# Sixteen heads on one core: value products in bursts of eight, a third place for probabilities, and another order over a batch's 64 steps

### What is the reference?

```python
# third layer: x = x + attention(layernorm(x), ctx)
Q = _split_heads(query @ W_q.T + b_q)      # 8 batches, 16 heads, 512 x 16
K = _split_heads(key @ W_k.T + b_k)
V = _split_heads(value @ W_v.T + b_v)
scores = jnp.einsum('bhqd,bhkd->bhqk', Q, K) / jnp.sqrt(jnp.float32(D_K))
probs = jax.nn.softmax(scores, axis=-1)
attn = jnp.einsum('bhqk,bhkd->bhqd', probs, V)
return attn.transpose(0, 2, 1, 3).reshape(B, S, D_MODEL) @ W_o.T + b_o
# fourth layer: x = x + recurrence(layernorm(x)); a step takes one batch of 512 rows
def step(c, xt):
    ft = jax.nn.sigmoid(xt @ wf.T + c @ uf.T + bf)
    it = jax.nn.sigmoid(xt @ wi.T + c @ ui.T + bi)
    gt = jnp.tanh(xt @ wc.T + c @ uc.T + bc)
    return (ft * c + it * gt, None)
c_final, _ = lax.scan(step, c0, x)
h = jnp.tanh(jnp.einsum('tbi,oi->tbo', x, wo) + c_final @ uo.T + bo)
```

### What does the change do?

Value products now come in bursts of eight matmuls, two key tiles at a time, after every eighth step. Probabilities get a third place, which lies in the part of the last projection's buffer that belongs to batches 6 and 7. The maxima are turned by a product with an identity of the one-pass type instead of a transpose. The gate f shares its buffer with g. Small constants are loaded later, and the steps of a batch's remaining work stand in another order.

```diff
-SHARED = {6: ("T3", 1), 8: ("M1", 0), 11: ("A1", 1), 22: ("M2", 0), 30: ("T0", 0), 34: ("X0", 1), 36: ("X1", 1),
-          40: ("M3", 0), 43: ("T1", 0), 47: ("A0", 0), 52: ("T2", 0), 55: ("M4", 0)}
-PIECES = {"O": ((1, 18), (1, 19), (1, 20), (1, 23)),
-          "H": ((2, 27), (2, 28), (2, 30), (2, 31)),
-          "i": ((1, 39), (1, 40), (1, 42), (1, 44), (1, 46), (1, 48), (1, 50), (1, 51)),
-          "g": ((1, 54), (1, 56), (1, 58), (1, 59), (1, 60), (1, 62), (1, 63), (2, 0)),
-          "f": ((2, 3), (2, 4), (2, 7), (2, 10), (2, 12), (2, 14))}
+SHARED = {5: ('T3', 1), 8: ('M1', 0), 10: ('A1', 1), 23: ('M2', 0), 30: ('T0', 0), 33: ('X0', 1), 36: ('X1', 1), 39: ('M3', 0), 43: ('T1', 0), 46: ('A0', 0), 52: ('T2', 0), 54: ('M4', 0)}
+PIECES = {'O': ((1, 19), (1, 20), (1, 22), (1, 24),), 'H': ((2, 27), (2, 28), (2, 29), (2, 31),), 'i': ((1, 39), (1, 43), (1, 44), (1, 45), (1, 46), (1, 48), (1, 50), (1, 51),), 'g': ((1, 53), (1, 54), (1, 56), (1, 57), (1, 59), (1, 60), (1, 62), (1, 63),), 'f': ((2, 3), (2, 4), (2, 7), (2, 11), (2, 12), (2, 14),)}
-TAKE_LONG = {52: ("i", 0, 1), 53: ("i", 1, 1), 1: ("g", 0, 2), 2: ("g", 1, 2), 15: ("f", 0, 2), 16: ("f", 1, 2),
-             32: ("H", 0, 2), 33: ("H", 1, 2)}
+TAKE_LONG = {51: ('i', 0, 1), 52: ('i', 1, 1), 63: ('g', 0, 1), 0: ('g', 1, 2), 15: ('f', 0, 2), 16: ('f', 1, 2), 31: ('H', 0, 2), 32: ('H', 1, 2)}
-OUT_AT = 3
+OUT_AT = 1
-ADD = (24, 26)
-STATS, AGGREGATE, RSTD_AT, NORM = (27, 28), 29, 30, (32, 33)
-FORGET, UPDATE = (17, 21), (19, 23)
-PRODUCT_AT = 3
-CUT_ACT, CUT_POOL = (20, 24), (20, 24)
-CONST_AT = 8
+PRODUCT_AT = 2
+CONST_AT = 56
+AGGREGATE = 28
+RSTD_AT = 31
+ADD = (24, 25)
+STATS = (25, 27)
+NORM = (31, 32)
+FORGET = (17, 19)
+UPDATE = (17, 21)
+CUT_ACT = (23, 24)
+CUT_POOL = (23, 26)
...
+    def prob(tile):
+        return late_xwo if tile % 3 == 2 else prob_pair[:, tile % 3]
...
-                    wait(act, s["burst_done"], n // 4 - 1)
-                    nc.scalar.activation(prob[:, kc % 2, head, :], s2[st % 2], ACT.Exp, scale=0.25).then_inc(s["exp_done"], 1)
+                    wait(act, s["burst_done"], (n // 4 - 3) // 2 + 1)
+                    nc.scalar.activation(prob(n // 4)[:, head, :], s2[st % 2], ACT.Exp, scale=0.25).then_inc(s["exp_done"], 1)
...
-                if st % 4 == BURST and 4 <= n - BURST <= STEPS * B:
-                    before = (st - BURST - 4) % STEPS
-                    g, kc = before // 16, before % 16 // 4
+                if st % 8 == BURST and 8 <= n - BURST <= STEPS * B:
+                    first = (n - BURST - 8) // 4
+                    g = first // 4 % NG
                     pe.wait_ge(s["exp_done"], n - BURST)
...
-                    for j in range(GH):
-                        last = nc.tensor.matmul(out_bank[32 * j:32 * j + 32, :], values[:, g, kc, VW * j:VW * j + 32],
-                                                prob[:, kc % 2, j, :], start=(kc == 0), stop=(kc == ST - 1))
+                    for tile in (first, first + 1):
+                        kc = tile % 4
+                        for j in range(GH):
+                            last = nc.tensor.matmul(out_bank[32 * j:32 * j + 32, :], values[:, g, kc, VW * j:VW * j + 32],
+                                                    prob(tile)[:, j, :], start=(kc == 0), stop=(kc == ST - 1))
...
-                            parts = max_parts[:, t, :, :, :].rearrange("p j r n -> p (j r n)").bitcast(F32)
-                            last = nc.tensor.transpose(shared[0:2 * GH, t * P:(t + 1) * P], parts, ident[:, :])
+                            parts = max_parts[:, t, :, :, :].rearrange("p j r n -> p (j r n)")
+                            last = nc.tensor.matmul(shared[0:2 * GH, t * P:(t + 1) * P], parts, ident_r[:, :],
+                                                    start=True, stop=True)
```

More of the change, by code:

```diff
@@ L1309 @@
 LEAD = 30
-SHARED = {6: ("T3", 1), 8: ("M1", 0), 11: ("A1", 1), 22: ("M2", 0), 30: ("T0", 0), 34: ("X0", 1), 36: ("X1", 1),
-          40: ("M3", 0), 43: ("T1", 0), 47: ("A0", 0), 52: ("T2", 0), 55: ("M4", 0)}
-PIECES = {"O": ((1, 18), (1, 19), (1, 20), (1, 23)),
[4 rows of a table removed]
+SHARED = {5: ('T3', 1), 8: ('M1', 0), 10: ('A1', 1), 23: ('M2', 0), 30: ('T0', 0), 33: ('X0', 1), 36: ('X1', 1), 39: ('M3', 0), 43: ('T1', 0), 46: ('A0', 0), 52: ('T2', 0), 54: ('M4', 0)}
+PIECES = {'O': ((1, 19), (1, 20), (1, 22), (1, 24),), 'H': ((2, 27), (2, 28), (2, 29), (2, 31),), 'i': ((1, 39), (1, 43), (1, 44), (1, 45), (1, 46), (1, 48), (1, 50), (1, 51),), 'g': ((1, 53), (1, 54), (1, 56), (1, 57), (1, 59), (1, 60), (1, 62), (1, 63),), 'f': ((2, 3), (2, 4), (2, 7), (2, 11), (2, 12), (2, 14),)}
 PIECE_AT = {st: (job, n, delta) for job, at in PIECES.items() for n, (delta, st) in enumerate(at)}
-TAKE_LONG = {52: ("i", 0, 1), 53: ("i", 1, 1), 1: ("g", 0, 2), 2: ("g", 1, 2), 15: ("f", 0, 2), 16: ("f", 1, 2),
-             32: ("H", 0, 2), 33: ("H", 1, 2)}
+TAKE_LONG = {51: ('i', 0, 1), 52: ('i', 1, 1), 63: ('g', 0, 1), 0: ('g', 1, 2), 15: ('f', 0, 2), 16: ('f', 1, 2), 31: ('H', 0, 2), 32: ('H', 1, 2)}
 BURST = 1
-OUT_AT = 3
-SPLIT = (1, 17, 33, 49)
-ADD = (24, 26)
-STATS, AGGREGATE, RSTD_AT, NORM = (27, 28), 29, 30, (32, 33)
-FORGET, UPDATE = (17, 21), (19, 23)
-PRODUCT_AT = 3
-CUT_ACT, CUT_POOL = (20, 24), (20, 24)
-CONST_AT = 8
-END = 33
+OUT_AT = 1
+PRODUCT_AT = 2
+CONST_AT = 56
+END = 33
+AGGREGATE = 28
+RSTD_AT = 31
+SPLIT = (1, 17, 33, 49)
+ADD = (24, 25)
[5 more added lines that the diff above has]
+CUT_POOL = (23, 26)
 def timeline():
@@ L1377, in heads @@
     q_st, k_st = (m[f"{k}_st"] + [sb(f"{k}_stack{g}", [P, GH // 2, S], F32R) for g in range(EARLY, NG)] for k in "qk")
-    prob = sb("prob", [P, 2, GH, S])
+    prob_pair = sb("prob", [P, 2, GH, S])
     values = sb("values", [P, NG, ST, VROW])
@@ L1383, in heads @@
     xwo = m["xwo"]
-    bo_row = xwo[:, B * ST - 1, :]
+    bo_row = xwo[:, (B - 2) * ST - 1, :]
+    late_xwo = xwo[:, (B - 2) * ST:B * ST, :].rearrange("p t d -> p (t d)").rearrange("p (h s) -> p h s", h=GH)
     inv = sb("inv", [P, ST, GH])
@@ L1389, in heads @@
     max_parts = sb("max_parts", [P, ST, 2, 2, GH // 2], F32R)
+    ident_r = sb("ident_r", [P, P], F32R)
     shift_rows = sb("shift_rows", [2 * GH, S], F32R)
     c2 = sb("c2", [P, KC, S])
-    gate = {k: sb(f"gate_{k}", [P, KC, S]) for k in "fig"}
+    gate = {k: sb(f"gate_{k}", [P, KC, S]) for k in "ig"}
+    gate["f"] = gate["g"]
     bias = {k: sb(f"bias_{k}", [P, KC]) for k in "figc"}
@@ L1444, in load_values @@
                 n = NG * b + g
-                wait(sp, s["burst_done"], 4 * (n - 3))
+                wait(sp, s["burst_done"], 2 * (n - 3))
                 sp.dma_start(values[:, g, :, :], m["v_scr"][b:b + 1, g].rearrange("o (t p) w -> p (o t) w", p=P))\
@@ L1464, in _ @@
             sp.dma_start(bo_row, A["L1_xattn_b_o"].partition_broadcast(P)).then_inc(s["bo_in"], 16)
-            for k, name in (("f", "L1_ffn_bf"), ("i", "L1_ffn_bi"), ("g", "L1_ffn_bc"), ("c", "L1_ffn_in_c")):
-                sp.dma_start(bias[k][:, :], A[name].rearrange("(k p) -> p k", p=P)).then_inc(s["const_in"], 16)
             for n in range(NG * B):
                 shift(n)
+                if n < 4:
+                    k, name = (("c", "L1_ffn_in_c"), ("i", "L1_ffn_bi"), ("g", "L1_ffn_bc"), ("f", "L1_ffn_bf"))[n]
+                    sp.dma_start(bias[k][:, :], A[name].rearrange("(k p) -> p k", p=P)).then_inc(s["const_in"], 16)
                 if n + 3 < NG * B:
@@ L1481, in _ @@
                     n = STEPS * b + st
-                    kc, head = st % 16 // 4, head_of(st)
+                    head = head_of(st)
                     act.wait_ge(s["s2_full"], n + 1)
-                    wait(act, s["burst_done"], n // 4 - 1)
-                    nc.scalar.activation(prob[:, kc % 2, head, :], s2[st % 2], ACT.Exp, scale=0.25).then_inc(s["exp_done"], 1)
+                    wait(act, s["burst_done"], (n // 4 - 3) // 2 + 1)
+                    nc.scalar.activation(prob(n // 4)[:, head, :], s2[st % 2], ACT.Exp, scale=0.25).then_inc(s["exp_done"], 1)
                 group = NG * b + st // 16
                 if st % 16 == OUT_AT and 1 <= group <= NG * B:
-                    act.wait_ge(s["burst_done"], 4 * group)
+                    act.wait_ge(s["burst_done"], 2 * group)
                     if group > 1:
@@ L1509, in _ @@
                     if job == "H":
+                        if batch == B - 2 and c == 0:
+                            act.wait_ge(s["burst_done"], 2 * NG * B)
                         tiles = slice(batch * ST + 2 * c, batch * ST + 2 * c + 2)
@@ L1514, in _ @@
                         if job == "f" and c == 0:
+                            act.wait_ge(s["gated"], batch + 1)
+                        if job == "g" and c == 0:
                             act.wait_ge(s["state_new"], 2 * (batch + 1))
@@ L1580, in _ @@
                         dve.wait_ge(s["shared_full"], done(SHARED_ORDER, M_JOBS[group - 1]))
+                    if group == 0:
```

(17 more changed lines are left out.)

### What did one profiled run look like?

One profiled execution on the slowest core, in us unless ns is written; L12 is line 12 of the kernel. 1 busy time (PEld: TensorE's weight loads), 2 busy tenths in 40 slices (PEclk: granted clock), 3 DMA queues, 4 the chain that ended last, 5 costly groups with the idle time before them and its releaser, 6 DMA issues. The chain is left out here.

```text
span 1211.0 us, 19906 instructions
## 1 busy us (share of the span) xinstructions
PE 981.6 (81%) x6603; PEld 606.7 (50%) x6610; DVE 853.7 (70%) x1712; ACT 681.1 (56%) x1161; POOL 292.8 (24%) x304
## 2 busy tenths in 40 slices
PE   1799999994574776789989899899898998998870
PEld 0687888873232454434435545455454454554550
DVE  5578888887699587678766856767568676672217
ACT  4355655553686783056646656566466565665323
POOL 3114444444332443440001101101011020110224
PEclk9999999998798798779979989899799998998996
DMA  6633333330101044312212211121122121200004
GB/s 210 197 111 110 109 109 109 107 93 4 35 26 36 10 137 136 96 48 66 65 34 65 60 39 53 46 57 44 42 55 63 37 62 37 65 2 1 1 1 143
DMA packets 76428, 82.35 MB, mean 68 GB/s; under 512 B 41152, under 2 KB 55360, under 8 KB 76352
## 3 DMA queue, kind: packets, MB, share of 16 engines
q1 hardware_dynamic: 74608, 79.20, 22.3%
q10 hardware_dynamic: 1744, 2.16, 0.6%
HBM read 54.34 MB, written 26.48 MB: 67 GB/s over the span
## 5 line engine op out<-in xcount | busy, mean ns | idle before, releaser
L1573 DVE TENSOR_REDUCE heads_minus_max<-banks 128x1 f32<-128x512 f32 x512 | 345.8, 689 | 168.5 <-PE banks L1733 164.4
L1485 ACT ACTIVATE heads_prob<-banks 128x512 f32<-128x512 f32 x512 | 300.9, 598 | 250.1 <-PE banks L1724 248.6
L1745 PE MATMUL banks<-heads_prob,heads_values 128*32 128x512 f32 x1024 | 146.4, 646 | 0.0
L1733 PE MATMUL banks<-k_stack,q_stack 48*128 48x512 f32 x256 | 120.3, 481 | 10.1 <-DMA heads_values<-v_scratch 9.5
L1733 PE MATMUL banks<-heads_k_stack,heads_q_stack 48*128 48x512 f32 x256 | 113.7, 458 | 5.5 <-DVE heads_minus_max L1573 5.3
L1724 PE MATMUL banks<-heads_q_stack,heads_k_stack 50*128 50x512 f32 x256 | 116.1, 472 | 0.7 <-ACT heads_prob L1485 0.7
L1724 PE MATMUL banks<-q_stack,k_stack 50*128 50x512 f32 x256 | 109.9, 448 | 4.2 <-ACT heads_prob L1485 4.1
L1702 PE MATMUL banks<-heads_x_parts,weights 64*128 64x512 f32 x576 | 91.6, 422 | 17.9 <-DVE heads_x_parts L1542 8.2
L1653 POOL TENSOR_TENSOR heads_gate_i<-heads_gate_i,heads_gate_g 128x1024 f32<-128x1024 f32 x8 | 19.3, 2409 | 345.7 <-ACT heads_gate_g L1516 345.7
L1724 PEld LDWEIGHTS banks<-heads_q_stack,heads_k_stack 50*128 50x128 f32 x256 | 48.9, 198 | 77.4 <-ACT heads_prob L1485 51.6
L1724 PEld LDWEIGHTS banks<-q_stack,k_stack 50*128 50x128 f32 x256 | 47.2, 188 | 76.5 <-ACT heads_prob L1485 61.8
(11 more groups left out here) (250 smaller groups left out, 1940.7 us busy)
## 6 DMA issues: line engine op xcount, KB each, us to landing
mask_in<-in_mask SPq DMA_DIRECT2D x8, 1024.0 KB, 5.4
k_scratch<-attend_k SPq DMA_DIRECT2D x64, 128.0 KB
q_scratch<-h SPq DMA_DIRECT2D x32, 256.0 KB
v_scratch<-attend_v SPq DMA_DIRECT2D x32, 168.0 KB, 6.2
heads_values<-v_scratch SPq DMA_DIRECT2D x32, 168.0 KB
ctx_in<-in_ctxT SPq DMA_DIRECT2D x8, 512.0 KB, 6.1
x<-in_x SPq DMA_DIRECT2D x8, 512.0 KB, 5.9
k_stack<-k_scratch SPq DMA_DIRECT2D x32, 128.0 KB
```

Source lines behind the costliest of these rows:

```text
L1485: nc.scalar.activation(prob[:, kc % 2, head, :], s2[st % 2], ACT.Exp, scale=0.25).then_inc(s["exp_done"], 1)
L1573: nc.vector.tensor_reduce(minus_max[:, tile, head:head + 1], s1[st % 2], AX_X, ALU.max, negate=True).then_inc(s["max_done"], 1)
L1733: nc.tensor.matmul(s1[st % 2], q_st[g][at, slot, tile * P:(tile + 1) * P], k_st[g][at, slot, :], start=True, stop=True).then_inc(s["s1_ful ...
L1745: last = nc.tensor.matmul(out_bank[32 * j:32 * j + 32, :], values[:, g, kc, VW * j:VW * j + 32], prob[:, kc % 2, j, :], start=(kc == 0), s ...
```

### What were the times without the change?

| what | before |
|---|---|
| median of 3 runs | 1215.49 us (1209.16 to 1217.65) |
| the profiled execution, its own time | 1212.85 us |
| its span | 1211.0 us |
| mean granted TensorE clock | 0.925 |
| TensorE busy | 981.6 us (81%) |
| VectorE busy | 853.7 us (70%) |
| ScalarE busy | 681.1 us (56%) |
| GpSimd busy | 292.8 us (24%) |

### What happened to the run time?

Faster: a run takes 4.0% less time than it did.

The changed kernel takes 1165.44 us (median of 4 runs, 1163.22 to 1169.28), beside 1215.12 us for the kernel before (4 runs); the ratio is 0.9601, with a 95% interval of 0.9557 to 0.9645: 4% faster, about 50 us. The profiled execution's span fell from 1211.0 to 1164.5 us. All of it lies where the scores are made. From the first score product of the softmax to the last, the trace of before has 615.5 us (513.1 to 1128.6), that of after 568.2 us (514.1 to 1082.4); what follows the last one is 82.5 us before and 82.1 after.

A forecast was written before the change was run, and what follows sets the result against it. TensorE was taken to bound most of the heads' stage, idle once a batch around the layer norm for VectorE. Terms of 15, 4, 5, 6 and 5 us sum to 35, 33 kept: 1182 us, range 1160 to 1206.

The forecast's parts named there:

- Half of the waits around the norm go: Around the layer norm, once a batch, TensorE's waits for VectorE (29.4 us in six visits) would shrink by half, 15 us.
- Merged bursts save 6 us by filling and draining: Value products: each of 64 merged pairs of bursts saves 0.1 to 0.2 us, less where VectorE is the limit; 6 us.
- f no longer waits for g's bank: Gate pieces: the last piece of g comes earlier, so f's wait for its bank goes; 5 of 6.2 us.
- The turn: The 32 turns of the maxima, 0.60 us each, may lose a third: 5 us, hidden in part.
- The clock may stay up: Behind the norm, shorter holes may keep the granted clock from falling to 0.50: some 6 us over six visits, 4 counted.
- The way to the other side: Bursts of about 2 us starve ScalarE and VectorE, holes stay unshortened: 0.3 us for 64 bursts, about 1224 us; no own chance.

### Why was the prediction right, and where its sizes were off?

**The main cause.** The prediction said that TensorE bounds the stage and stands idle once a batch for VectorE, and that a new order would shorten this. That is what happened: of the 6.68 us that a batch lost (batch 5, 78.39 to 71.71), 4.82 are idle time of TensorE (7.90 to 3.08), the rest shorter busy time. But neither part does it by itself. The new order with bursts of four (and the one-pass turn) has a ratio of 0.9802 to the kernel before, bursts of eight with the old order 1.0006, both together 0.9601. Batch 5, which spends 6.8 us at a granted clock of 0.50 in each of these kernels, says the same at equal clock: 75.29, 78.64 and 71.71 us, beside 78.39 before. The measured gain is that of an order and a burst length that fit each other: with long bursts and the old steps around the layer norm the ratio is 0.9778, with long bursts and the old steps everywhere else 0.9726; the first loses 3.39 us a batch against the changed kernel, the second 3.44. The new steps around the norm by themselves, with bursts of four and all else as before, take only 1.05 us off batch 5.

**The range and the size.** The forecast was 1182 us, within 1160 to 1206; 1165 was measured. The gain is 50 us where 33 were forecast (35 summed), and the time lies 5 us inside the range: the mechanism was right in the main, while that the number still fits is owed to a wide range. Term by term:

- *Half of the waits around the norm go (15 of 29.4 us).* More than two thirds went. The three waits (the turn X0 of the normalised rows for these rows, X1 for VectorE to empty the shared bank, and behind them the first piece of gate i, after the change the turn of maxima M3, for the same) were 4.9 us a batch (29.4 in six visits) and are 1.3 after (1.5 + 4.9 + 2.8 us in seven). The reason given for taking only half was that VectorE is full just ahead of the norm and its work only moves. That holds for the 4 us window that was read, but over the whole run-up to the norm it was not full: in steps 16 to 33 it was busy 17.30 of 18.94 us (91%) before and 16.66 of 17.11 (97%) after. TensorE stood in that stretch too, before the first piece of the last projection (H), for VectorE's addition of the attention's output (3.5 us in five visits); with the addition a step earlier that wait is gone, and with long bursts and the old steps around the norm it is 1.2 us a visit.
- *Merged bursts save 6 us by filling and draining.* As TensorE's own time the guess of 0.1 to 0.2 us a pair was right: from the start of a burst to the next instruction a burst of four took 0.996 us, one of eight 1.854, so 0.14 us a pair. As an effect it was wrong in both directions: alone the bursts gave nothing, on top of the new order about 24 us. The prediction did set the long burst ahead of the turn of the normalised rows, but under the waits, and gave the burst itself only its fill and drain. With the new order that turn starts 2.17 us after the burst's start whether the burst has four products or eight, with a wait of 1.11 or 0.24 us, so that the second half of the burst costs nothing there. Of the rest of the 3.58 us a batch (75.29 to 71.71) the largest part lies in steps 16 to 33 (18.57 to 17.11 us).
- *f no longer waits for g's bank, 5 of 6.2 us.* That wait went. A new one of 4.6 us in seven visits stands before the first piece of g, for i's bank, so that less was won than forecast; with the steps away from the norm put back both are 6 us. That wait for i's bank comes with the long bursts: it is there with bursts of eight in the old order too (6.1 us), and in no row with bursts of four.
- *The turn, 5 us.* Right: 0.530 us to the next instruction before, 0.335 after, 0.195 for each of 32 is 6 us, and with the transposes put back a batch took 0.63 us more (1173.35 us in all). The Trainium skill ("TensorE: Matmul & The Clock Gate", Part 4: PE-mode transpose) gives about 275 ns for a 128x128 transpose in the context of one kernel, beside a figure in isolation that is for bf16; the trace agrees, with 286 ns for an fp32 transpose of the outputs. The one-pass product of the maxima takes 245 ns.
- *The clock may stay up, 4 us.* Behind the norm it does not: after, too, it falls to 0.50 there, for 6.8 us in each of batches 2 to 6. That it can stay up, and what this is worth, is seen with the new steps around the norm alone, bursts and all else as before: in its trace batches 2 to 4 have no stretch at 0.50, and batch 4 takes 75.15 us; batch 5 has 6.8 us at 0.50 and takes 77.34. So the price is 2.19 us a batch, twice the 1.06 us that the forecast took from a single window, and of the 17.7 us that this trace gains in seven batches an estimated 14 are the clock (44 us less at 0.50, at that price). Something near the 4 us came another way: from the first score product of the softmax to the last, 88.7 us lie at 0.50 before and 75.1 after, since longer stretches, such as the 17.1 us of batch 4 (which took 82.2 us, where batches with 6.8 us took 78.4), are missing; at 2.19 us for 6.8 that is an estimated 4 us, from one execution of each kernel.

**The way to the other side** was that a burst of 2 us starves VectorE and ScalarE, for which VectorE ahead of the norm pays, with 1224 us as its price. (0.3 us for 64 bursts are 19 us, which gives 1235; what the prediction took off again, it doesn't say.) With bursts of eight in the old order something of this is seen, though that the starving is the reason is not shown: steps 16 to 33 take 19.69 us instead of 18.94 and the scores wait for the maxima, 4.4 us instead of 0.6, which with the other waits eats what the bursts save. It does not outweigh them (1213.38 us beside 1213.73), and with the new order these steps get shorter, not longer.

That the same gaps come back in every batch is itself a sign. The Trainium skill ("Perfetto Trace Analysis", Optimization Strategy) says that the same gap, repeated on the engine that should be saturated, can mean that there are not enough buffers. The trace agrees for two of them: before the change X1 waited 2.1 us a batch for VectorE to empty the one shared bank, and f 1.0 us for the banks that g held.

**What stays open.** Why longer bursts help steps 16 to 33 with the new order by 1.46 us and hurt them with the old one by 0.75 is shown as waits, but not traced to one step; and which of the steps away from the norm carries the 15 us was not split further. The shared buffer of f and g and the later loading of the constants were in no run by themselves. Why the clock stayed up in three batches of one kernel and fell in the batches behind them, with about the same idle time (5.84 and 5.65 us), is open.

### What carries over to other kernels?

Price a longer burst by what stands behind it, not by its fill and drain alone: placed ahead of a wait it fills the wait for nothing, placed ahead of work that others wait for it moves the wait. An engine that is busy 91% of a stretch is not full yet; look for where the other engine stands for it in the same stretch. Two changes tuned to each other have to be tried in all four corners, since either one alone may show little or nothing. Where the clock falls in some repeats of a stage and not in others, compare repeats at equal clock before a gain is put down to the steps.

### What did the runs show of the hardware?

A matmul appended to a stream costs less than its row in the profile: eight more instructions in a burst add 1.854 - 0.996 = 0.858 us, 0.107 us each, while the row of one lasts 0.592 us (median) and eight by themselves hold TensorE 0.996 us. Busy time of TensorE is a poor measure here: it fell by 14.6 us (981.6 to 967.0) in a change that gave 50. In the kernel after, the granted clock fell once in each of batches 2 to 6, at the same place behind the norm, with TensorE busy 2.61 of the 4 us ahead of the fall in the one window shown. With the new steps around the norm alone it stayed at 1.00 through the same steps of batch 4, with TensorE busy 11.35 of 14.79 us, and fell in batch 5: 6.8 us at 0.50 cost 2.19 us of the batch.
